# Four-bit stages: steps of four tiles, with the rounding step and the normalisation on ScalarE and the scale-back product on GpSimd

## The edit

Two groups, or two pairs, are quantised in one call. ScalarE applies the normalisation and computes the rounding step (less a constant that VectorE adds with the value), and GpSimd multiplies by the scale, which is kept negative. In a step `j`, VectorE quantises pairs 2j and 2j + 1 and multiplies pairs 2j + 2 and 2j + 3; TensorE runs two `gate_up` and then two `down`. The weights use the same parts.

```diff
+def ln_shift(c, e, k, nmr, shift, g, base):
+    e.wait_ge(k["rs"], base * NG + g + 1)
+    e.scalar_tensor_tensor(nmr[:, GT * g:GT * g + GT], k["mv"][:, GT * g:GT * g + GT, 0], -1.0,
+                           k["rstd"][:, GT * g:GT * g + GT], ALU.mult, ALU.mult).then_inc(shift, 1)
+def ln_apply_act(c, e, k, nmr, shift, g, base):
+    e.wait_ge(shift, base * NG + g + 1)
+    for t in range(GT * g, GT * g + GT):
+        e.activation(k["dst"][:, t, :], k["src"][:, t, :], ACT.Identity, bias=nmr[:, t:t + 1],
+                     scale=k["rstd"][:, t:t + 1]).then_inc(k["out"], 1)
...
+            weights.rescale(e)
...
+            weights.step_above(e)
             weights.take(e)
...
-        for k, h in enumerate(halves):
-            ready(k)
-            step(k, e.tensor_scalar(big[:, h], mag[:, h], 1.0, self.MAGIC, ALU.max, ALU.mult))
-        for k, h in enumerate(halves):
-            ready(k)
-            step(k, e.tensor_tensor(r[:, h], y[:, h], big[:, h], ALU.add))
-        for k, h in enumerate(halves):
-            ready(k)
-            step(k, e.tensor_tensor(r[:, h], r[:, h], big[:, h], ALU.subtract))
-        for k, h in enumerate(halves):
-            ready(k)
-            e.tensor_tensor(q[:, h], r[:, h], wide(scale, h), ALU.mult).then_inc(done, 1)
...
+        self.c, self.nb, self.half = c, nb, (slice(0, nb // 2), slice(nb // 2, nb))
+        self.amax, self.inv, self.nscale = sb("amax", [P, nb]), sb("inv", [P, nb]), sb("nscale", [P, 2, nb])
+        self.y, self.mag, self.above = (sb(n, [P, nb, BLOCK]) for n in ("y", "mag", "above"))
+        self.r = sb("r", [P, 2, nb, BLOCK])
+        self.s = {n: c.sem(f"{name}_{n}") for n in ("amax", "scale", "inv", "y", "mag", "above", "sum", "rounded")}
+    def wide(self, t, k):
+        h = self.half[k]
+        return t[:, h].unsqueeze(2).broadcast_to([P, h.stop - h.start, BLOCK])
+    def front(self, e, x, call):
+        s, u = self.s, mybir.dt.uint32
+        scale = self.nscale[:, call % 2]
+        for k, h in enumerate(self.half):
+            e.tensor_reduce(self.amax[:, h], x[k], AX, ALU.max, apply_absolute_value=True).then_inc(s["amax"], 1)
+        for k, h in enumerate(self.half):
+            e.wait_ge(s["amax"], 2 * call + k + 1)
+            e.tensor_scalar(scale[:, h], self.amax[:, h], -1.0 / 6.0, -1e-12, ALU.mult, ALU.min).then_inc(s["scale"], 1)
+        for k, h in enumerate(self.half):
+            e.wait_ge(s["scale"], 2 * call + k + 1)
+            e.reciprocal(self.inv[:, h], scale[:, h]).then_inc(s["inv"], 1)
+        for k, h in enumerate(self.half):
+            e.wait_ge(s["inv"], 2 * call + k + 1)
+            e.scalar_tensor_tensor(self.y[:, h], x[k], -1.0 + 2.0 ** -22, self.wide(self.inv, k), ALU.mult, ALU.mult)\
+                .then_inc(s["y"], 1)
+        for k, h in enumerate(self.half):
+            e.wait_ge(s["y"], 2 * call + k + 1)
+            e.tensor_scalar(self.mag[:, h].bitcast(u), self.y[:, h].bitcast(u), 0x7F800000, None, ALU.bitwise_and)\
+                .then_inc(s["mag"], 1)
+    def step_above(self, e, call):
+        for k, h in enumerate(self.half):
+            e.wait_ge(self.s["mag"], 2 * call + k + 1)
+            e.activation(self.above[:, h], self.mag[:, h], ACT.Relu, bias=self.c.neg_magic[:, 0:1], scale=self.MAGIC)\
+                .then_inc(self.s["above"], 1)
+    def add(self, e, call):
+        for k, h in enumerate(self.half):
+            e.wait_ge(self.s["above"], 2 * call + k + 1)
+            e.scalar_tensor_tensor(self.r[:, call % 2, h], self.above[:, h], self.MAGIC, self.y[:, h], ALU.add, ALU.add)\
+                .then_inc(self.s["sum"], 1)
+    def subtract(self, e, call):
+        for k, h in enumerate(self.half):
+            e.wait_ge(self.s["sum"], 2 * call + k + 1)
+            r = self.r[:, call % 2, h]
+            e.scalar_tensor_tensor(r, self.above[:, h], self.MAGIC, r, ALU.add, ALU.subtract).then_inc(self.s["rounded"], 1)
+    def rescale(self, e, q, call, k, done):
+        e.wait_ge(self.s["rounded"], 2 * call + k + 1)
+        e.tensor_tensor(q, self.r[:, call % 2, self.half[k]], self.wide(self.nscale[:, call % 2], k), ALU.mult).then_inc(done, 1)
...
-        self.fp4.quantise(e, blocks(self.rq[:, :]), blocks(self.rows[:, :]), self.nb, self.quant)
+        self.fp4.front(e, [blocks(self.rows[:, :])[:, h] for h in self.fp4.half], 0)
+        self.fp4.add(e, 0)
+        self.fp4.subtract(e, 0)
+    def step_above(self, e):
+        self.fp4.step_above(e, 0)
+    def rescale(self, e):
+        for k, h in enumerate(self.fp4.half):
+            self.fp4.rescale(e, blocks(self.rq[:, :])[:, h], 0, k, self.quant)
     def turn(self, e):
...
+    NP, NS = NT // 2, NT // 4
     zn, zq, zT = sb("z", [P, NT, D]), sb("zq", [P, NT, D]), sb("zT", [P, NT * P])
-    sg, h, hq = sb("sg", [P, 2, 2, FQ]), sb("h", [P, 2, 2, FQ]), sb("hq", [P, 2, 2, FQ])
+    sg, h, hq = sb("sg", [P, 2, 2, FQ]), sb("h", [P, 4, 2, FQ]), sb("hq", [P, 4, 2, FQ])
     hT = sb("hT", [P, 2, 3, P])
+    nmr = sb("nmr", [P, NT])
     ln = layernorm_steps(c, st, tag, c.x, zn)
     wgu, wd = c.wgu, c.wd
-    fx, fh = Fp4(c, st, tag + "x", GT * D // BLOCK), Fp4(c, st, tag + "h", 2 * FQ // BLOCK)
+    fx, fh = Fp4(c, st, tag + "x", 2 * GT * D // BLOCK), Fp4(c, st, tag + "h", 4 * FQ // BLOCK)
     s = {n: c.sem(f"{tag}_{n}") for n in (
-        "zq", "turned", "zT", "up", "silu", "h", "hq", "hturn", "hT", "down", "out")}
+        "shift", "zq", "turned", "zT", "up", "silu", "h", "hq", "hturn", "hT", "down", "out")}
     ps = c.ps
-    NP = NT // 2
+    def group(t, g):
+        return blocks(grp(t, g).rearrange("p t d -> p (t d)"))
+    def pair(t, i):
+        return blocks(t[:, i % 4].rearrange("p t f -> p (t f)"))
     with nc.Block() as block:
         @block.gpsimd
         def _(e):
             for g in range(NG):
                 ln_rstd(c, e, ln, g)
+            for g in range(NG):
+                fx.rescale(e, group(zq, g), g // 2, g % 2, s["zq"])
+            for i in range(NP):
+                if i >= 4:
+                    e.wait_ge(s["hturn"], 2 * (i - 4) + 2)
+                fh.rescale(e, pair(hq, i), i // 2, i % 2, s["hq"])
         @block.vector
         def _(e):
+            def product(i):
+                e.wait_ge(s["silu"], i + 1)
+                e.wait_ge(s["up"], i + 1)
+                e.tensor_tensor(h[:, i % 4], sg[:, i % 2], ps[:, 2:4, 0:FQ], ALU.mult).then_inc(s["h"], 1)
             def residual(i):
                 e.wait_ge(s["down"], 2 * i + 2)
                 xs = c.x[:, 2 * i:2 * i + 2, :]
...
             for g in range(NG):
                 ln_stats(c, e, ln, g)
                 if g:
-                    ln_apply(c, e, ln, g - 1)
-            ln_apply(c, e, ln, NG - 1)
-            for g in range(NG):
-                e.wait_ge(ln["out"], GT * g + GT)
-                fx.quantise(e, blocks(grp(zq, g).rearrange("p t d -> p (t d)")),
-                            blocks(grp(zn, g).rearrange("p t d -> p (t d)")), GT * D // BLOCK, s["zq"])
-            for i in range(NP):
-                e.wait_ge(s["silu"], i + 1)
-                e.wait_ge(s["up"], i + 1)
-                e.tensor_tensor(h[:, i % 2], sg[:, i % 2], ps[:, 2:4, 0:FQ], ALU.mult).then_inc(s["h"], 1)
-                e.wait_ge(s["h"], i + 1)
-                if i >= 2:
-                    e.wait_ge(s["hturn"], 2 * i - 2)
-                fh.quantise(e, blocks(hq[:, i % 2].rearrange("p t f -> p (t f)")),
-                            blocks(h[:, i % 2].rearrange("p t f -> p (t f)")), 2 * FQ // BLOCK, s["hq"])
-                if i:
-                    residual(i - 1)
+                    ln_shift(c, e, ln, nmr, s["shift"], g - 1, 0)
+            ln_shift(c, e, ln, nmr, s["shift"], NG - 1, 0)
+            e.wait_ge(ln["out"], 2 * GT)
+            fx.front(e, [group(zn, 0), group(zn, 1)], 0)
+            fx.add(e, 0)
+            fx.subtract(e, 0)
+            e.wait_ge(ln["out"], 4 * GT)
+            fx.front(e, [group(zn, 2), group(zn, 3)], 1)
+            fx.add(e, 1)
+            product(0)
+            fx.subtract(e, 1)
+            product(1)
+            for j in range(NS):
+                if j >= 2:
+                    e.wait_ge(s["hq"], 2 * (j - 1))
+                e.wait_ge(s["h"], 2 * j + 2)
+                fh.front(e, [pair(h, 2 * j), pair(h, 2 * j + 1)], j)
+                if j:
+                    residual(2 * j - 2)
+                if j + 1 < NS:
+                    product(2 * j + 2)
+                fh.add(e, j)
+                if j:
+                    residual(2 * j - 1)
+                if j + 1 < NS:
+                    product(2 * j + 3)
+                fh.subtract(e, j)
+            residual(NP - 2)
             residual(NP - 1)
         @block.tensor
...
                 ins.then_inc(s["up"], 1)
             def down(i):
+                e.wait_ge(s["hq"], i + 1)
                 for k in range(2):
                     t = 2 * i + k
-                    e.wait_ge(s["hq"], 2 * i + k + 1)
```

(66 more changed lines are left out.)

## The program it belongs to

```python
def fp4_quant_dequant(x):                     # blocks of 16 along the last dimension
    xb = x.reshape(shape[:-1] + (shape[-1] // BLOCK, BLOCK))
    scale = jnp.max(jnp.abs(xb), axis=-1, keepdims=True) / 6.0
    scale = jnp.maximum(scale, jnp.float32(1e-12))
    xn = xb / scale
    idx = jnp.searchsorted(_MID, jnp.abs(xn)) # grid 0, 0.5, 1, 1.5, 2, 3, 4, 6
    q = _GRID[idx] * jnp.sign(xn) * scale
    return q.reshape(shape)

def fp4_linear(x, w):
    return jnp.einsum('bsk,nk->bsn', fp4_quant_dequant(x), fp4_quant_dequant(w))
...
# each four-bit stage, z the layer norm of x:
# x = x + fp4_linear(silu(fp4_linear(z, w_gate)) * fp4_linear(z, w_up), w_down)
```

## Where the time went without the edit

| what | value |
|---|---|
| time, median of 3 runs | 2531.49 us (2530.76 to 2533.58) |
| the profiled execution, its own time | 2532.8 us |
| its span in the trace | 2531.0 us |
| mean granted clock of TensorE | 0.925 |
| last four-bit stage, first instruction of VectorE to end of the last residual | 2435.20 to 2524.70 us |
| first product on h (L1625) in it | 2463.65 us |
| two later products L1625, one pair apart | 2477.59 and 2484.73 us |
| granted clock from 2464 to 2529 us | 0.82 |
| weights quantised on VectorE | 642.55 to 651.25 us |
| first residual of that MLP (L986) on VectorE | 651.16 us |
| last gelu of that MLP (L912) on ScalarE | 659.45 to 660.14 us |

### One profiled run, no edit

The page is one execution under the profiler, slowest core; times in us unless marked ns, Lnnn a source line. Parts: engine busy times, 40 slices in busy tenths (PEclk is TensorE's granted clock), DMA queues, the critical chain, the costliest instruction groups (busy, mean ns, idle before and its releaser), DMA issues. The chain is left out here.

```text
span 2531.0 us, 42235 instructions
## 1 busy us (share of the span) xinstructions
PE 2110.9 (83%) x15601; PEld 1291.1 (51%) x15601; DVE 1795.3 (71%) x4422; ACT 1171.5 (46%) x1936; POOL 528.5 (21%) x399
## 2 busy tenths in 40 slices
PE   3999999997899988899978888888864678888746
PEld 2677777776544434544446666666642411111434
DVE  5677777774655455555467777777779889999688
ACT  2555554551454431444433343333321289999612
POOL 2333333331200002000023444344430000000210
PEclk8899999998899996899989999999986889999978
DMA  1000000000064430254420000000000050100000
GB/s 60 11 12 12 11 12 8 12 12 24 12 156 119 119 83 1 65 142 119 116 63 22 21 9 21 21 11 21 21 0 0 9 179 17 34 18 17 20 1 17
DMA packets 75349, 102.80 MB, mean 41 GB/s; under 512 B 27835, under 2 KB 54259, under 8 KB 69235
## 3 DMA queue, kind: packets, MB, share of 16 engines
q1 hardware_dynamic: 65971, 100.35, 14.9%
q10 hardware_dynamic: 9216, 0.27, 0.2%
HBM read 90.10 MB, written 10.49 MB: 40 GB/s over the span
## 5 line engine op out<-in xcount | busy, mean ns | idle before, releaser
L2312 DVE TENSOR_REDUCE qc_mx<-ps 128x1 f32<-128x1024 f32 x256 | 298.9, 1217 | 17.8 <-PE ps L2328 17.7
L2287 ACT ACTIVATE qc_E<-ps,qc_mx 128x1024 f32<-128x1024 f32 x256 | 284.7, 1114 | 28.3 <-DVE qc_mx L2312 28.2
L1169 DVE TENSOR_TENSOR moe_sg<-moe_sg,moe_us 128x512 f32<-128x512 f32 x192 | 132.1, 691 | 221.6 <-ACT moe_us L1266 221.6
L1262 ACT ACTIVATE moe_sg<-ps 128x512 f32<-128x512 f32 x192 | 114.7, 597 | 191.6 <-PE ps L1218 191.3
L2328 PE MATMUL ps<-qa_qs,qa_ks 64*128 64x512 bf16 x512 | 155.7, 392 | 53.8 <-ACT qc_E L2287 44.3
L1218 PE MATMUL ps<-moe_zT,moe_w 128*128 128x512 f32 x384 | 198.9, 600 | 0.0
L1221 PE MATMUL ps<-moe_zT,moe_w 128*128 128x512 f32 x384 | 197.8, 597 | 0.0
L1228 PE MATMUL ps<-moe_sg,moe_w 128*128 128x512 f32 x384 | 192.1, 592 | 0.0
L2337 PE MATMUL ps<-qc_E,qc_vz 128*32 128x512 f32 x1024 | 140.8, 624 | 6.4 <-DVE qc_vz L2306 3.6
L2328 PEld LDWEIGHTS ps<-qa_qs,qa_ks 64*128 64x128 bf16 x512 | 28.1, 95 | 226.7 <-ACT qc_E L2287 210.9
L904 PE MATMUL ps<-la_h1T,la_W 128*128 128x512 f32 x256 | 121.8, 621 | 23.9 <-ACT la_hid L912 15.8
(11 more groups left out here) (415 smaller groups left out, 4534.1 us busy)
## 6 DMA issues: line engine op xcount, KB each, us to landing
moe_cb<-moe_rows SPq DMA_DIRECT2D x30, 768.0 KB, 5.5
moe_cb<-moe_rows SPq DMA_DIRECT2D x32, 512.0 KB, 6.4
moe_cb<-moe_rows SPq DMA_DIRECT2D x30, 256.0 KB, 5.7
moe_w<-in_moe_w SPq DMA_DIRECT2D x48, 128.0 KB, 2.1
gdn_Ab<-gdn_blocks SPq DMA_DIRECT2D x16, 256.0 KB, 3.3
la_W<-in_la_W SPq DMA_DIRECT2D x16, 256.0 KB, 2.8
qa_qs<-qk_rows SPq DMA_DIRECT2D x8, 512.0 KB, 4.2
qa_ks<-qk_rows SPq DMA_DIRECT2D x8, 512.0 KB, 5.1
```

Source lines behind the costliest of these rows:

```text
L1169: e.tensor_tensor(sg[:, r, :], sg[:, r, :], us[:, r, :], ALU.mult).then_inc(s["au"], 1)
L1262: e.activation(sg[:, r, :], ps[:, 2 * m % 4, :], ACT.Silu).then_inc(s["silu"], 1)
L2287: e.activation(E[:, t % 3, h, :], slot(u), ACT.Exp, bias=mx[:, u % 8:u % 8 + 1], accum_out=zs[:, u % 8:u % 8 + 1]).then_inc(s["drained"], 1)
L2312: e.tensor_reduce(mx[:, u % 8:u % 8 + 1], slot(u), AX, ALU.max, negate=True).then_inc(s["mx"], 1)
```

## A guess before measuring

VectorE's pace gives way to a per-step loop through TensorE's queue and PSUM's one pair. Each four-bit stage adds about 11.5 us (6.4 start, 2 steps, 3 clock), twice 23, weights 5: 2531.5 + 28 = 2559.5; predicted 2559 us, range 2540 to 2580.

## Timing with the edit

Run time went up by 1.7%.

The changed kernel takes 2575.08 us (median of 4 runs, 2572.86 to 2575.98) against 2531.78 us, a ratio of 1.0169 (95% interval 1.0151 to 1.0187): 43.3 us slower.

A forecast was written before the change was run, and what follows sets the result against it.

The forecast's parts named there:

- VectorE bound the stage before: Four-bit stage: VectorE set the pace at 14.3 us per four tiles; its own work falls to about 10.7 us.
- The loop per step: Middle step of a four-bit stage: both `down`s precede the next `gate_up` in TensorE's queue, 16.8 us against 14.3.
- The first step: First step of four tiles on h in a four-bit stage: 13.7 us.
- The last step: Last step of four tiles in a four-bit stage, to the final residual: 14.5 us.
- The clock: Four-bit stage: granted clock, already 0.82, sags with more gaps in TensorE's work, +3 us.
- The start of a stage: Four-bit stage: normalisation on ScalarE gains 2 us, but `gate_up(1)` follows all groups' transposes; first front on h +6.4 us.
- The weights' stage: MLP beside the weights: rounding step behind all gelus delays VectorE's first residual and the third `down`, +5 us.
- The way to not slower: TensorE and ScalarE drain sooner, VectorE stays the bound, each step gives back 3.6 us: near 2520; faster 0.06, same 0.03.

## Looking back

### Why the direction was right and the size too small

The main cause of the 43.3 us: the stage's pace went from VectorE to a loop through TensorE's queue, where both `down`s of a step stand ahead of the `gate_up` that VectorE's next product needs. Moving one `gate_up` ahead of them, and nothing else but the silus with it, took 22.6 us back, a little over half of the loss. Two more orders (the second `gate_up` of a stage ahead of the turning of its last two groups, and two residuals ahead of the wait for the rounding step in the MLP beside the weights) took 18.1 us, to 2534.4 us. Steps of one pair, with these two orders and a `gate_up` ahead of each `down`, ended at 2512.75 us, 19.6 us faster than the kernel before, with the moved work still on ScalarE and GpSimd. With the product on h alone back on VectorE the changed kernel took 2567.1 us, 8.0 less; 5 us of that lie in the two stages.

A step here is the work on four tiles, from VectorE's first reduction on h to its next one; a stage has four of them.

- **VectorE bound the stage before, and its work would fall to 10.7 us per four tiles.** Right: it was busy for 14.2 of every 14.3 us before, and for 11.5 of 18.7 and of 19.2 us in the two middle steps after, 0.9 us of it stretched by GpSimd. It was idle for 7.2 and 7.7 us in them, where the forecast had 5 to 6.
- **The loop per step: forecast 16.8 us, measured 18.7 and 19.2.** That the `gate_up` stands behind both `down`s was right, and the part from it on took the forecast time (10.2 us of 10.3). The path up to it was not the one that the forecast named. That had VectorE's front, a residual and the second `down`'s matmuls, 6.5 us; measured were 8.5 us. GpSimd's product and the first `down`, which the forecast left out, came last: GpSimd gave the first tiles 1.3 us after the step began, and then the two `down`s took 7.1 us, with a granted clock of 0.50 in the first. The clock was 0.83 and 0.80 over the two middle steps; with a `gate_up` ahead of the `down`s it was 1.00.
- **The first step: forecast 13.7 us, measured 15.4.** The `gate_up` for its second product began when TensorE had stood for 5.2 us, ran mostly at the lower clock and took 4.3 us, where those of the next steps took 2.5: that is the whole difference.
- **The last step: forecast 14.5 us, measured 21.15.** The largest miss, over 6 us per stage. Its two pairs have nothing behind them to overlap with: 23.6 us passed from the last product to the last residual, 11.4 before, and 12.9 with steps of one pair. Behind the last subtraction come GpSimd's product and both `down`s, 9.7 us in a row with a granted clock of 0.65; and the rounding step stood on ScalarE behind copies for the `down`s, so VectorE waited 1.74 us for it. With the product on h back on VectorE the last step took 17.9 us, so that about half of the miss hangs on GpSimd's product and on what followed from it.
- **The clock: forecast 3 us per stage.** The sign was right and the size too small: the steps from the first reduction to the last residual took 74.5 us, where the forecast had 61.8 and those 3 (1.7 us more in the first step, 1.9 and 2.4 in the middle ones, 6.6 in the last). The granted clock itself fell little, from 0.84 over that part of the last stage to 0.79. What changed is that TensorE now stands on the path. Before, a `down` at the slow clock cost nothing until the last pair. In the lines below, of the kernel before, the matmuls of one took 2.61 us instead of 1.60, and VectorE's products still came 7.13 us apart:

```profile
2506.14 0.88 DVE L1625 TENSOR_TENSOR fp_h<-fp_sg,ps 128x704 f32<-128x704 f32 x1
...
2506.94 2.61 PE L1667 MATMUL ps<-wd,fp_hT 128*128 128x128 f32 x12
...
2513.27 0.88 DVE L1625 TENSOR_TENSOR fp_h<-fp_sg,ps 128x704 f32<-128x704 f32 x1
```

The trace of before had the price of each `down` at both levels (0.98 and 1.60 us, or 1.54 and 2.93 in its last pair), and the sum used the fast ones. For matmuls with few rows, between whose groups the matrix engine waits for DMA, the Trainium skill, on the page "TensorE: Matmul & The Clock Gate", section "HAM oscillation — how this bites in real kernels", advises restructuring the loop so that more matmuls run before the wait and the engine stays warm. Here the wait was for GpSimd, and by the 0.83 and 1.00 above the trace agrees: in the middle steps the order of the queue alone did it.

- **The start of a stage: forecast +6.4 us, measured +4.0** in the last stage and +3.0 in the first. Of the 2.4 us between forecast and last stage, 0.9 lie in the normalisation, which brought the first quantisation forward by 2.9 us and not 2; the rest is the chain of quantisation, turning, `gate_up` and silu behind it. Its cause was right: with `gate_up(1)` ahead of the turning of groups 2 and 3 the first reduction on h came 4.7 us sooner.
- **The weights' stage: forecast +5 us, measured +7.2.** The residual behind the rounding step stopped TensorE for 4.84 us as forecast (the third `down` began at 659.25 us before, while the forecast took 659.4, near the last gelu's start); left out was that the 64 matmuls behind the stop would run slower (8.79 against 7.31 us), and some 0.6 us ahead of it. With two residuals moved ahead of the wait, they took 7.31 us again.
- **The way to not slower, VectorE remaining the bound, near 2520 us.** It did not come about in the changed kernel. It did with steps of one pair, where VectorE was busy without a gap for 40 us and the kernel took 2512.75 us.

In sum, the forecast had 23 us for two stages and 5 for the weights; measured were 35.2 and 7.2. The start of a stage was forecast too long and the steps too short, the last one by 6.6 us.

### What to carry to other kernels

When work leaves the bottleneck engine, follow the loop through the buffer of which there is one: an engine whose queue puts other work ahead of what refills it can set the new pace, as TensorE did here. A larger step saves fixed cost per instruction, but its last one has no partner and is paid in full. Where the new order puts TensorE on the path and lets it stand, as here for 4.6 us ahead of the first `down`, take the price of its matmuls from rows at the slow clock, and put work that is ready ahead of work that waits.

### What was not expected of the hardware

A tiny operation of VectorE waited for GpSimd. In a middle step of the last stage of the changed kernel, the two 128x44 scale operations took 1124 and 174 ns, together 1.22 us, where they took 0.30 us with the product on h put back on VectorE; the first ended as GpSimd's second product did. The other way round, GpSimd's first product of the step, begun during VectorE's two-input subtraction, took 1964 ns and the second 1382 ns. The 128x704 reductions, which also ran beside GpSimd, kept their 877 ns. The Trainium skill, page "SBUF — State Buffer", section "SBUF: two separate sides", says that GpSimd and VectorE share one pair of ports as an exclusive lock: VectorE takes it in a two-port mode, or with two inputs in SBUF while GpSimd reads SBUF, and the one that comes second waits for the whole instruction; these four durations agree with it. With steps of one pair the same stall was there (128x22 scale operations at 435 ns mean, 173 before) and was cheap beside what the move gave.
